# Destination halves of a graph network: group sums added into PSUM at an address from a register

### What does this kernel compute?

```python
def rgcn_conv(x, src, dst, edge_type, W, root, bias):          # layer 1, called twice
    x_src = x[src]
    msg = jnp.zeros((src.shape[0], W.shape[2]), x.dtype)
    for r in range(NUM_RELATIONS):
        msg = msg + jnp.where((edge_type == r)[:, None], x_src @ W[r], jnp.zeros((), x.dtype))
    norm = 1.0 / jnp.maximum(cnt[dst, edge_type], 1.0)
    agg = jax.ops.segment_sum(msg * norm[:, None], dst, num_segments=num_nodes)
    return agg + x @ root + bias
...
for i in range(NREPEATS):                                       # layer 2, twice
    m = jnp.einsum('ei,eio->eo', hx[edge_src], W)
    agg = jax.ops.segment_sum(m, edge_dst, num_segments=n_nodes)
    hx = _gru_cell(agg * inv_deg[:, None], hx, ...)
...
agg = jnp.zeros_like(features).at[dst].add(x[src])              # layer 3
```

### Which lines change?

The sums of all 98 blocks stand in seven PSUM banks through a destination half, 32 columns a block: columns 0 to 15 take the first and the third part, columns 16 to 31 the second. TensorE reads eight block numbers of the chunk into registers and adds each product straight to its block's columns. All PSUM tiles become views of one tensor. The banks are zeroed by a matmul ahead of each half and closed by one behind it, and seven reduces on VectorE bring the sums to SBUF. The scans, the picks, ScalarE's copies and GpSimd's sums of these halves go.

```diff
-        psW = [ps(f"psW{i}", 2 * 512) for i in range(2)]
-        psM = ps("psM", 2 * 512)
-        psT, psH = ps("psT", 512), ps("psH", 512)
+        PS = ps("PS", 8 * 512)
+        psM, psT, psH = PS[:, 0:1024], PS[:, 3072:3584], PS[:, 3584:4096]
+        psW = [PS[:, 1024 + i * 1024:2048 + i * 1024] for i in range(2)]
+        SUM_BANKS = -(-NB * 2 * F // 512)
...
             for n in range(len(NAMES)):
                 source_pass(n)
-                dest_sums(n)
...
-                        if not (first and b == 0):
-                            keep(n, k - 1, 1 - h, first and n == 0 and b < 3)
...
-                act.wait_ge(scans_done, 2 + n)
-                pick(LASTC, node3(AGG), GR)
...
+                def zeros_into_banks(**kw):
+                    for i in range(SUM_BANKS):
+                        last = mm(PS[:, i * 512:(i + 1) * 512].rearrange("p (r k) -> p r k", r=4), IDENTB[:, :],
+                                  over(ZERO[:, 0:P // 2].bitcast(BF16), 4, P), skip_group_check=True, **kw)
+                    return last
...
+                zeros_into_banks(start=True, stop=False)
+
                 def quad(t, first):
                     for b in range(DEEP):
-                        h = b % 2
                         k = t * DEEP + (b + n * NCH)
+                        blocks = nc.values_load_multi_w_load_instructions(BLOCKC[0:1, bass.ds((t * DEEP + b) * GC, GC)], engines=[ENG.PE],
+                                                                          min_val=0, max_val=NB - 1)[1]
                         for s in range(2):
                             hold(pe, "pe", dst_hot, k * 2 + s + 1)
                             if s == 0:
                                 hold(pe, "pe", ms_in[b], t * per + (per + base))
-                                if not (first and n == 0 and b < 2):
-                                    hold(pe, "pe", sums_moved, k - 1)
                             for g in range(UG):
+                                at = blocks[s * UG + g] * (2 * F)
                                 for q in range(Q):
                                     c = (g * Q + q) * P
                                     m = ((s * UG + g) * Q + q) * W3
-                                    last = mm(psM[:, h * 512 + (s * UG + g) * W3:h * 512 + (s * UG + g + 1) * W3],
-                                              D[s][:, c:c + P], MS[b][:, m:m + W3], start=(q == 0), stop=(q == Q - 1))
+                                    mm(PS[:, bass.ds(at, 2 * F)], D[s][:, c:c + P], MS[b][:, m:m + 2 * F],
+                                       start=False, stop=False, skip_group_check=True)
+                                    last = mm(PS[:, bass.ds(at + F, F)], D[s][:, c:c + P], MS[b][:, m + 2 * F:m + W3],
+                                              start=False, stop=False, skip_group_check=True)
                             last.then_inc(dst_summed, 1)
 
                 loop_pairs(pe, quad, end=QUADS)
+                zeros_into_banks(start=False, stop=True).then_inc(blocks_summed, 1)
...
-                dve.wait_ge(sums_kept, NCH * (n + 1))
-                total(MASKC, GR, F, None, LASTC, AGG3)
+                dve.wait_ge(blocks_summed, n + 1)
+                for i in range(SUM_BANKS):
+                    o = AGG3[:, i * 512 // (2 * F):min(NB, (i + 1) * 512 // (2 * F)), :]
+                    n_blocks = o.shape[1]
+                    st.did(v.tensor_reduce(o, PS[:, i * 512:i * 512 + n_blocks * 2 * F].rearrange("p (j a f) -> p j f a", a=2, f=F), AX.X, ALU.add))
+                st.settle()
```

More of the change, by code:

```diff
@@ L134, in gnn_kernel @@
         DPOS = sb("DPOS", [P, NG], I32)
-        MASKA, MASKC = sb("MASKA", [P, NG], BF16), sb("MASKC", [P, NG], BF16)
-        BLOCK = sb("BLOCK", [1, NG], I32)
-        LASTA, LASTC = sb("LASTA", [1, NB], I32), sb("LASTC", [1, NB], I32)
+        MASKA = sb("MASKA", [P, NG], BF16)
+        BLOCKS = sb("BLOCKS", [33, NG], I32)
+        BLOCK, BLOCKC = BLOCKS[0:1, :], BLOCKS[32:33, :]
+        LASTA = sb("LASTA", [1, NB], I32)
         GTAB = [sb(f"GTAB{i}", [P, NB], F16) for i in range(4)]
@@ L236, in gnn_kernel @@
         GR0 = big[:, 0:NG * 17].rearrange("p (g k) -> p g k", k=17)
-        GR = big[:, 0:NG * F].rearrange("p (g k) -> p g k", k=F)
         XP = big[:, NG * 17:NG * 17 + NB * W3 // 2].bitcast(BF16).rearrange("p (j a k) -> p j a k", j=NB, a=3)
         assert NG * 17 + NB * W3 // 2 <= BIG
-        KEPT = [TA[:, h * 384:(h + 1) * 384] for h in range(2)]
-        PARTSUM = [TA[:, 768 + h * GC * F:768 + (h + 1) * GC * F].rearrange("p (g f) -> p g f", g=GC) for h in range(2)]
         SUMS = hots[:, 0:NB * 17].rearrange("p (j k) -> p j k", j=NB)
@@ L343, in gnn_kernel @@
         part_hi, part_rest, part_mid, rows_made = (sem(n) for n in ("part_hi", "part_rest", "part_mid", "rows_made"))
-        dst_hot, dst_summed, sums_kept = sem("dst_hot"), sem("dst_summed"), sem("sums_kept")
-        sums_moved, parts_added = sem("sums_moved"), sem("parts_added")
+        dst_hot, dst_summed = sem("dst_hot"), sem("dst_summed")
+        blocks_summed = sem("blocks_summed")
         keys_cast, keys_doubled = sem("keys_cast"), sem("keys_doubled")
@@ L962, in sum_pass @@
                 loop_pairs(act, pair, end=CPAIRS)
[L964 to L969, removed]
             def dest_keys(n):
@@ L983, in quad @@
                         nc.scalar.copy(KD[h][:, :, :], doubled(DKB[:, sl], GC * Q)).then_inc(keys_doubled, 1)
-                        if not (first and b == 0):
-                            keep(n, k - 1, 1 - h, first and n == 0 and b < 3)
                 loop_pairs(act, quad, end=QUADS)
-                keep(n, NCH - 1, 1, False)
             for n, name in enumerate(NAMES):
@@ L1089, in _ @@
             turn(psT[0:1, P:P + NB], SMALL[0:NB, 9:10])
-            turn(psT[0:1, 2 * P:2 * P + NB], SMALL[0:NB, 10:11])
             for i in range(2):
@@ L1315, in dest_pass @@
                 base = 0 if n == 0 else 32 * QUADS + (n - 1) * 16 * QUADS
+                def zeros_into_banks(**kw):
[3 more added lines that the diff above has]
+                    return last
+                if NAMES[n][:4] == "conv":
+                    pe.wait_ge(found_read, NG * (n + 1))
+                elif NAMES[n][:4] == "edge":
+                    pe.wait_ge(w_read, NG * (n - 1))
+                    pe.wait_ge(x_copied, NG * (n - 1))
+                else:
+                    pe.wait_ge(found_free, 4 * NCH)
+                zeros_into_banks(start=True, stop=False)
                 def quad(t, first):
                     for b in range(DEEP):
-                        h = b % 2
                         k = t * DEEP + (b + n * NCH)
+                        blocks = nc.values_load_multi_w_load_instructions(BLOCKC[0:1, bass.ds((t * DEEP + b) * GC, GC)], engines=[ENG.PE],
+                                                                          min_val=0, max_val=NB - 1)[1]
                         for s in range(2):
@@ L1655, in _ @@
             st.did(v.tensor_copy(LASTA[:, :], psT[0:1, P:P + NB]))
-            st.did(v.tensor_copy(LASTC[:, :], psT[0:1, 2 * P:2 * P + NB]))
             for i in range(2):
@@ L1661, in _ @@
             st.settle()
[L1662 to L1665, removed]
+            st.did(v.tensor_copy(BLOCK, cmp_a[0:1, :]))
+            st.did(v.tensor_copy(BLOCKC, cmp_c[32:33, :]))
+            st.did(v.memset(MASKA[:, 0:1], 0.0))
+            st.did(v.tensor_tensor(MASKA[:, 1:NG], cmp_a[:, 1:NG], cmp_a[:, 0:NG - 1], ALU.is_equal))
             st.settle()
```

### What does the profiler show before the change?

The page is one execution under the profiler, slowest core; times in us unless marked ns, Lnnn a source line. Parts: engine busy times, 40 slices in busy tenths (PEclk is TensorE's granted clock), DMA queues, the critical chain, the costliest instruction groups (busy, mean ns, idle before and its releaser), DMA issues.

```text
span 19322.4 us, 451669 instructions
## 1 busy us (share of the span) xinstructions
PE 10811.5 (56%) x126768; PEld 7551.0 (39%) x126768; DVE 14809.6 (77%) x21946; ACT 4673.8 (24%) x16407; POOL 11949.1 (62%) x12551
## 2 busy tenths in 40 slices
PE   1643444444446777565545554777765777763224
PEld 1533343444434555355535553333333333332113
DVE  3855776666767777799989998999998999994007
ACT  0000000000004555333423432233322222222332
POOL 0026777777777777477766776455554555565776
PEclk9877878777875556588858885888875888865555
DMA  8001111111114444233353334222233222233434
GB/s 341 18 14 28 31 31 31 33 31 31 31 26 109 118 120 118 79 118 117 117 104 111 120 119 107 100 102 105 106 105 91 105 103 106 102 114 99 143 141 111
DMA packets 1540040, 1802.75 MB, mean 93 GB/s; under 512 B 1066442, under 2 KB 1250554, under 8 KB 1462394
## 3 DMA queue, kind: packets, MB, share of 16 engines
q1 hardware_dynamic: 1218394, 1339.64, 22.9%
q0 software_dynamic: 293936, 297.88, 4.9%
q10 hardware_dynamic: 27120, 157.58, 2.0%
HBM read 1135.91 MB, written 658.41 MB: 93 GB/s over the span
## 4 chain that ended last, share of the span: by engine, by line
issue 30%; POOL 27%; DVE 25%; PE 11%; ACTq 2%; DVEq 2%; ACT 1%; DMA 1%; SPq 0%; POOLq 0%
POOL msg_rows L588 13%; POOL rec_rows L588 12%; PE psW L1289 5%; DVE hots L1950 3%; PE psM L1331 3%; DVE NORM L1928 3%; DVE TA L1818 2%; ACTq L771 2%; DVE AR L1792 2%; DVE TA L1921 1%; POOL parts L673 1%; PE psM L1282 1%; DVE big L1850 1%; DVE big L1538 1%; DVE TYPB L1928 1%
## 5 line engine op out<-in xcount | busy, mean ns | idle before, releaser
L588 POOL DMA_INDIRECT msg_rows<-parts,DPX x4800 | 4641.3, 967 | 1941.7 <-issue 1393.8
L588 POOL DMA_INDIRECT rec_rows<-big,PUT x3224 | 3220.5, 999 | 1041.5 <-issue 976.9
L1289 PE MATMUL psW<-FW,hids 64*128 64x512 f32 x7680 | 2710.4, 785 | 628.2 <-DVE NORM L1928 459.6
L1950 DVE TENSOR_TENSOR hots<-COL1B,KD 128x2048 bf16<-128x2048 bf16 x1200 | 1642.4, 1408 | 1352.7 <-ACT KD L983 1248.4
L1921 DVE TENSOR_REDUCE TA<-NORM 128x64 f32<-128x1088 f32 x1440 | 1836.8, 1276 | 0.0
L1928 DVE TENSOR_TENSOR NORM<-psW,AR 128x1024 f32<-128x1024 f32 x1440 | 1739.2, 1215 | 71.7 <-PE psW L1289 63.7
L1263 PE MATMUL psW<-TA,hots 128*128 128x128 bf16 x11520 | 956.2, 250 | 1106.5 <-ACT TA L853 1017.9
L1900 DVE TENSOR_TENSOR hids<-psW,TB 128x512 f32<-128x512 f32 x1920 | 1301.9, 683 | 237.7 <-PE psW L1263 205.7
L673 POOL TENSOR_TENSOR parts<-TB,parts 128x512 bf16<-128x512 f32 x480 | 558.3, 1163 | 1340.1 <-ACT parts L864 1334.6
L763 ACT CAST big<-ETYP 128x52 f32<-128x52 int32 x62 | 17.7, 286 | 5611.5 <-DMA rec_rows<-big,PUT 4055.4
L1263 PEld LDWEIGHTS psW<-TA,hots 128*128 128x128 bf16 x11520 | 844.6, 114 | 1175.7 <-issue 1175.7
(11 more groups left out here) (404 smaller groups left out, 28017.1 us busy)
## 6 DMA issues: line engine op xcount, KB each, us to landing
hots<-hot_rows SPq DMA_DIRECT2D x600, 1024.0 KB
hot_rows<-hots SPq DMA_DIRECT2D x240, 512.0 KB
hids<-hid_rows SPq DMA_DIRECT2D x240, 512.0 KB
hots<-msg_rows SPq DMA_DIRECT2D x300, 384.0 KB, 3.2
parts<-msg_rows SPq DMA_DIRECT2D x300, 384.0 KB, 3.3
msg_rows<-parts,DPX POOLq DMA_INDIRECT x4800
rec_rows<-TB ACTq DMA_DIRECT2D x4, 16800.0 KB, 102.4
TB<-rec_rows SPq DMA_DIRECT2D x240, 280.0 KB
```

The costliest lines, as they stand in the source:

```text
L588: return nc.gpsimd.indirect_dma_start(out=rows[:, :], out_offset=bass.IndirectOffsetOnAxis(ap=idx, axis=0), in_=slot[:, c * w:(c + 1) * w] ...
L1289: last = mm(psW[g % 2][:, b * 512:(b + 1) * 512], HT2[h][rows, g * P:(g + 1) * P], FW2[rows, :], start=True, stop=True)
L1950: v.tensor_tensor(D[s].rearrange("p (c k t) -> p c k t", c=16, t=2), pair_cols(COL1B, 16, P), pair_keys(KD[h][:, s * 16:(s + 1) * 16, :], ...
```

### How long did it take before?

| what | value |
|---|---|
| time, median of 3 runs | 19323.25 us (19314.54 to 19335.04) |
| the profiled execution, its own time and its span | 19324.23 us, 19322.4 us |
| PE busy | 10811.5 us, 56% |
| DVE busy | 14809.6 us, 77% |
| ACT busy | 4673.8 us, 24% |
| POOL busy | 11949.1 us, 62% |
| one-hots of the destination halves (L1950), 1200 | 1642.4 us |
| scans (L1850), 97 | 199.4 us |

### What happened to the run time?

The kernel now needs 7.7% more time.

The kernel became slower: 20822.57 us, median of 4 runs (20809.77 to 20828.02), against 19324.81 us before (19314.54 to 19335.04, 4 runs). The ratio is 1.0774, 95% interval 1.0761 to 1.0787. That lies inside the range of the forecast and 1180 us under its central time.

What follows compares the result with a forecast made beforehand. The prediction took VectorE to bound the destination passes before and TensorE's in-order queue after: 600 chunks at 5.0 us more add 3.0 ms, tails return 0.3 ms, giving 22000 us, range 20500 to 23300 us.

Steps and rivals of the forecast that it cites:

- TensorE's sequencer, not VectorE, would set the pace: Destination passes: TensorE's in-order queue paces each chunk, likeliest 7.8 us, instead of VectorE's one-hots at 2.81 us a chunk.
- The price of the loads: Start of each chunk: eight register loads on TensorE, judged by gaps of 2.98 us on ScalarE, 3.93 us on VectorE.
- 64 weight loads and matmuls would take 2.75 us: Each destination chunk: 64 weight loads and matmuls instead of 32, each weight load 43 ns, 2.75 us together.
- each matmul would cost a register operation of 46 to 57 ns: Each chunk on TensorE: one address operation for each of 64 matmuls, 2.9 to 3.6 us.
- the likeliest case: A destination chunk takes 7.8 us, with some overlap of loads and matmuls, between 6.5 and 9.4 us.
- its lower bound: A chunk of 6.5 us; 16 address operations, made once a group, would take 0.7 us.
- The sum: 600 chunks each 5.0 us longer add 3.0 ms, 0.3 ms comes back: about 22.0 ms.
- The likeliest chunk: A destination chunk at 7.8 us, with some overlap of loads and matmuls, 5.0 us more than before.
- The bounds of 6.5 to 9.4 us: Range for one destination chunk: register loads, 64 weight loads and matmuls, and address operations on TensorE.
- 300 us would come back from the tails: Ends of five destination passes: 325 us of scans and picks go, less some 5 us a pass for zeroing and reduces.
- The way to the other side: TensorE's loads and register operations run ahead, chunks stay at 2.81 us, only tails go: 19.02 ms; chance of faster 0.11.

### Why was the prediction right in direction and too high in size?

The main cause is the register loads. In every chunk of eight groups TensorE reads eight block numbers into registers, on the same sequencer that issues its matmuls, and none of the chunk's matmuls starts before that is done: one load of 0.59 us and eight register operations with their checks, 2.9 us, in a chunk that took 2.81 us before. With loads and register addresses replaced by fixed addresses the kernel took 18903 us instead of 20823 us; with the loads alone put back, 20153 us; with the chunk's loads taken out and the register addresses kept, 19215 us; with eight unused loads a chunk added to the kernel before, 20184 us instead of 19318 us. Halving the registers, so that each served two groups, took 802 us off the change.

- **That TensorE's sequencer, not VectorE, would set the pace: right.** The chunk went from 2.81 to 5.90 us, VectorE's share of the destination half from 97% to 41%, and both engines' waits say so: VectorE waits 3.29 us a chunk for a matmul, and TensorE's matmuls 3.25 to 3.30 us for "issue", which is where the loads stand.
- **The price of the loads, read from ScalarE's gap of 2.98 us and VectorE's of 3.93 us: right in size.** TensorE's own loads last 2.88 us, and its gap with the handshake is 3.3 us. The measure was a rough one: from load to last check ScalarE's eight had taken 2.35 us and VectorE's seven 3.56 us (medians), and 3.93 us was the longest of VectorE's gaps there, others being 2.97 to 3.56 us. The Trainium skill, Advanced Engine Details and Errata, section Sequencer Loop, says that other engine instructions can be read and queued while a control instruction executes. With eight unused loads a chunk added to the kernel before, that is not seen for the matmuls behind the loads: they needed none of the values, waits on semaphores stood between, and TensorE stood still for 2.7 us all the same. Only matmuls that stood ahead of a load ran on beside it, for 0.54 us. The measurement decides here.
- **That 64 weight loads and matmuls would take 2.75 us, at 43 ns each: wrong.** The 43 ns were 0.69 us of 16 weight loads divided by 16; from start to start the 48-column matmuls beside them were 40 ns apart. The matmuls of 32 and of 16 columns follow each other at 27 ns, so 64 take 1.73 us, at the same granted clock of 0.50. By themselves they do not set the pace: with all of them left in and the register work gone, TensorE waited for VectorE at 2.71 us a chunk, and leaving out half of them with their address operations took 630 us off the change, less than half of the 1500 us by which it is slower.
- **That each matmul would cost a register operation of 46 to 57 ns, 2.9 to 3.6 us a chunk: wrong in the likeliest case.** The trace after has 9600 address operations for 38400 matmuls, one for each of the two addresses of a group, 46 ns each: the sixteen a chunk that the prediction named for its lower bound. What they cost was also not sixteen times 46 ns, 0.74 us: with the loads kept, fixed addresses saved 670 us, 1.12 us a chunk. The chunk's matmuls then stood in 1.68 us instead of 2.37 us, and the next load began 0.30 us before the last of them, where in the change it begins with it. Alone, with the loads taken out of the chunks, addresses made from registers cost 312 us.
- **The sum.** The likeliest chunk was put at 7.8 us and is 5.90 us. Those 1.9 us, 600 times, are 1140 us, nearly all of the 1180 us by which 22000 us was too high. The bounds of 6.5 to 9.4 us both counted 2.75 us of matmuls; with 1.73 us the lower one comes to 5.5 us and the measured chunk lies inside. As it stood, the measured chunk lies under both bounds: 6.5 us would have made about 21.2 ms, and the time fell into the stated range because that reached lower than its own sum. The measured terms are 2.88 us of loads, 0.58 us from the last check to the first matmul, which the sum did not have, and 2.37 us from the first to the last matmul with the addresses in it, 5.83 us; no overlap is among them.
- **That 300 us would come back from the tails: right.** Scans and picks of 65.0 us became 6.6 us, five times, 292 us. The run without register work shows the gain: 18903 us, 414 us or 2.2% under the kernel before, with VectorE's one-hots again the pace. The tails are the larger part of it.
- **The way to the other side, that the loads run ahead while matmuls wait for VectorE: did not happen.** The load begins 0.03 us before the chunk's last matmul (median), and the matmuls of the next chunk begin 0.58 us after its last check. Where nothing uses the values, loads do run ahead, but only by 0.3 us (the change with fixed addresses) and 0.54 us (the kernel before with loads added).

The loads and the addresses from registers together make 1919 us, 18903 to 20823 us. How these divide between the two depends on which is added first: the loads bring 1249 us with fixed addresses and 1607 us behind addresses that are there already (19215 to 20823 us, with an address expression that was longer than the change's). Either way the loads are the larger part.

### What carries over to other kernels?

An address from a register is paid in the queue of the engine that uses it: here 0.33 us a register loaded, with the engine standing still, against matmuls of 27 ns. Before data-dependent addresses are moved onto an engine, count the registers a tile and compare them with what paces the tile; here eight of them were as long as the whole tile. Fewer loads give the time back: with four registers a chunk for eight the kernel took 802 us less, and with the loads out of the chunks and the addresses kept it was 0.5% faster than before. Both put sums into wrong blocks, so they tell the price; no run here has a kernel that keeps its sums right and the gain too.

### What was not expected of the hardware?

- One load instruction brought four registers in 332 ns and eight in 591 ns, 65 ns for each register more, but each register then took another 146 ns operation and an 18 ns check, in steps of 0.28 us. The load proper is the smaller part of the price here. In the kernel before, a load of seven registers took 1.62 us on VectorE and 1.54 us on ScalarE, and one of eight on ScalarE 0.55 us; why, no run here shows.
- GpSimd's additions take 2.5 to 2.8 times as long beside VectorE's one-hots. At the end of the last half of the kernel before, the two 128x128 additions of a chunk took 1.24 us (L696) and 1.11 us (L698) beside one-hots, and 0.45 us each once the last one-hot was done, at 19238.08 us. The Trainium skill, GPSIMD Engine Reference, section Specifications, says that GpSimd shares its SBUF interfaces with VectorE and contends with instructions of two SBUF inputs; the one-hot has two, and these numbers agree.
- VectorE's one-hots took 1408 ns on average in the kernel before and 1223 to 1227 ns after the change and in every experiment. In the run without register work they follow each other closely, and GpSimd has no sums beside them. But with the unused loads added to the kernel before, which keeps the sums, they took 1223 ns too, and there the second one-hot of each pair, with an addition beside it for some 80% of its time, took 1218 ns (median). So an addition beside a one-hot does not by itself lengthen it, and the cause of the 185 ns stays open.
- The first destination half began 54 us earlier after the change, though the diff hardly touches what stands ahead of it. GpSimd's issues of the records' scatter there, 3224 of them, took 3220.5 us in all before and 3174.5 us after, 46 us less; why, no run here shows.
